# Pairwise bilinear products: four output chunks a tile in a ring of two instead of eight in a ring of four

## What was changed

A tile has four chunks (118, 125, 133 and 120 pairs) in a ring of two buffers; the SBUF for it is about the same. In the first and the last tile each chunk is stored in two parts, so that transfers there are about as large as before; the first part of a chunk signals on a semaphore of its own. The counting semaphores that several steps shared are replaced by one for each step (`proj_ready[t]`, `unit_read[t]`), each bank of matrices or group of embeddings; TensorE waits for a group only at the first step that needs it. The order of the steps on each engine is unchanged.

```diff
-OUT_RING = 4
-CHUNKS = 8
+OUT_RING = 2
+CHUNKS = 4
+EDGE_PARTS = 2
...
+    edge_parts = []
+    for ts, n in zip(chunks, chunk_pairs):
+        part_of = {t: (first_pair[t] - first_pair[ts[0]] + sizes[t] // 2) * EDGE_PARTS // n for t in ts}
+        edge_parts.append([[t for t in ts if part_of[t] == k] for k in range(EDGE_PARTS)])
...
-        def wait_chunk_free(eng, r, b, c):
+        def wait_chunk_free(eng, r, b, c, last):
             if not is_first(r, b) or c >= OUT_RING:
                 eng.wait_ge(stored[c % OUT_RING], ((2 * r + b) * (CHUNKS // OUT_RING) + c // OUT_RING) * 16)
+            if is_first(r, b) and c >= OUT_RING:
+                eng.wait_ge(edge_stored[c % OUT_RING], c // OUT_RING * 16)
+            elif is_first(*before(r, b)) and c < OUT_RING:
+                eng.wait_ge(edge_stored[c % OUT_RING], CHUNKS // OUT_RING * 16)
+            elif last and c >= OUT_RING:
+                eng.wait_ge(edge_stored[c % OUT_RING], (CHUNKS + c) // OUT_RING * 16)
...
-                    on_dve, on_pool = products_before(r, b, ts[-1] + 1)
-                    sp.wait_ge(product_ready, on_dve)
-                    if any(relieved(r, b, t) for t in ts):
-                        sp.wait_ge(relief_ready, on_pool)
-                    sp.dma_start(out_rows[s, :, cols(first_pair[ts[0]], chunk_pairs[c])],
-                                 out_chunk[:, c % OUT_RING, cols(0, chunk_pairs[c])]).then_inc(stored[c % OUT_RING], 16)
+                    for part in (edge_parts[c] if last or is_first(r, b) else [ts]):
+                        sp.wait_ge(unit_read[max(t for t in part if not relieved(r, b, t))], s + 1)
+                        if any(relieved(r, b, t) for t in part):
+                            sp.wait_ge(relief_ready, relieved_before(r, b, part[-1] + 1))
+                        n = sum(sizes[t] for t in part)
+                        at = first_pair[part[0]] - first_pair[ts[0]]
+                        done = stored if part[-1] == ts[-1] else edge_stored
+                        sp.dma_start(out_rows[s, :, cols(first_pair[part[0]], n)],
+                                     out_chunk[:, c % OUT_RING, cols(at, n)]).then_inc(done[c % OUT_RING], 16)
...
             def project(r, b, t, last_tile):
                 s = 2 * r + b
-                kept = group_event(r, b, needs_group[t]) + 1
+                if t == 0 or needs_group[t] > needs_group[t - 1]:
+                    pe.wait_ge(group_kept[needs_group[t]], s + 1)
                 if is_first(r, b):
-                    kept = max(kept, event_of[("w", (first_pair[t] + sizes[t] - 1) // W_PAIRS)] + 1)
-                pe.wait_ge(bank_kept, kept)
-                if t >= UNITS or not is_first(r, b):
-                    user = (r, b, t - UNITS) if t >= UNITS else (*before(r, b), t - UNITS + NS)
-                    on_dve, on_pool = products_before(*user)
-                    if relieved(*user):
-                        pe.wait_ge(relief_copied, on_pool + 1)
-                    else:
-                        pe.wait_ge(product_ready, on_dve + 1)
+                    pe.wait_ge(w_bank_kept, needs_w[t])
+                if t >= UNITS:
+                    pe.wait_ge(unit_read[t - UNITS], s + 1)
+                elif not is_first(r, b):
+                    pe.wait_ge(unit_read[t - UNITS + NS], s)
...
-                last.then_inc(proj_ready, 1)
+                last.then_inc(proj_ready[t], 1)
...
-                    dve.wait_ge(proj_ready, s * NS + t + 1)
+                    dve.wait_ge(proj_ready[t], s + 1)
...
-                    last.then_inc(product_ready, 1)
+                    last.then_inc(unit_read[t], 1)
```

More of the change, by code:

```diff
@@ L64, in bilinear_interaction @@
     OUT_PAIRS = max(chunk_pairs)
+    edge_parts = []
+    for ts, n in zip(chunks, chunk_pairs):
+        part_of = {t: (first_pair[t] - first_pair[ts[0]] + sizes[t] // 2) * EDGE_PARTS // n for t in ts}
+        edge_parts.append([[t for t in ts if part_of[t] == k] for k in range(EDGE_PARTS)])
     relief = [t for t in range(NS) if t % RELIEF_EVERY == 0 and len(steps[t]) == 1]
-    ND, NR = NS - len(relief), len(relief)
+    NR = len(relief)
     NG = F // TURNED
@@ L105, in bilinear_interaction @@
     assert all(chunks) and all(set(chunks[c]) - set(relief) for c in range(CHUNKS))
+    assert EDGE_PARTS == 2 and all(set(part) - set(relief) for parts in edge_parts for part in parts)
     assert event_of[("v", NG)] == len(first_events) - 1 == NW + NG
@@ L142, in bilinear_interaction @@
         v_loaded = [sem(f"v_loaded{b}") for b in range(2)]
[L143 to L147, removed]
+        w_bank_turned = sem("w_bank_turned")
+        w_bank_kept = sem("w_bank_kept")
+        group_turned = [sem(f"group_turned{g}") for g in range(NG)]
+        group_kept = [sem(f"group_kept{g}") for g in range(NG)]
+        proj_ready = [sem(f"proj_ready{t}") for t in range(NS)]
+        unit_read = [sem(f"unit_read{t}") for t in range(NS)]
         relief_ready = sem("relief_ready")
         stored = [sem(f"stored{k}") for k in range(OUT_RING)]
+        edge_stored = [sem(f"edge_stored{k}") for k in range(OUT_RING)]
         block = ctx.enter_context(nc.Block())
@@ L166, in order, with relieved_before @@
                     if not (last and kind == "v" and n == NG)]
[L168 to L172, removed]
         def relieved(r, b, t):
             return t in relief and not is_first(r, b)
[L177 to L182, removed]
-        def wait_chunk_free(eng, r, b, c):
+        def relieved_before(r, b, t):
+            return (2 * r + b - 1) * NR + sum(n < t for n in relief)
+        def wait_chunk_free(eng, r, b, c, last):
             if not is_first(r, b) or c >= OUT_RING:
                 eng.wait_ge(stored[c % OUT_RING], ((2 * r + b) * (CHUNKS // OUT_RING) + c // OUT_RING) * 16)
+            if is_first(r, b) and c >= OUT_RING:
[4 more added lines that the diff above has]
+                eng.wait_ge(edge_stored[c % OUT_RING], (CHUNKS + c) // OUT_RING * 16)
         def in_chunk(t):
@@ L219, in _ @@
                 sp.wait_ge(stored[k], 16 * TILES * CHUNKS // OUT_RING)
+                sp.wait_ge(edge_stored[k], 16 * 2 * CHUNKS // OUT_RING)
         @block.tensor
@@ L225, in turn_w @@
                 pe.wait_ge(w_loaded[k % W_STAGES], 16 * (k // W_STAGES + 1))
-                pe.wait_ge(bank_kept, event_of[("w", k)])
+                if k > 0:
+                    pe.wait_ge(w_bank_kept, k)
+                g = max(g for kind, g in first_events[:event_of[("w", k)]] if kind == "v")
+                pe.wait_ge(group_kept[g % NG], 1 + g // NG)
                 for m in range(W_ROWS // 2):
@@ L231, in turn_w @@
                                             w_stage[rows, k % W_STAGES, cols(2 * m, 2)], identity[rows, rows])
-                last.then_inc(bank_turned, 1)
+                last.then_inc(w_bank_turned, 1)
             def turn_group(r, b, g):
@@ L238, in turn_group @@
                     if g > 0:
-                        pe.wait_ge(bank_kept, group_event(r, b, g))
+                        pe.wait_ge(group_kept[g - 1], 1)
+                        pe.wait_ge(w_bank_kept, sum(kind == "w" for kind, _ in first_events[:event_of[("v", g)]]))
                 elif is_first(*before(r, b)) and g == 0:
-                    pe.wait_ge(bank_kept, group_event(r, b, g))
+                    pe.wait_ge(group_kept[NG - 1], 1)
+                    pe.wait_ge(w_bank_kept, NW)
                 for k in range(TURNED):
@@ L246, in turn_group @@
                                             v[b][batch, cols(g * TURNED + k, 2)], identity[batch, batch])
-                last.then_inc(bank_turned, 1)
+                last.then_inc(group_turned[g], 1)
             def project(r, b, t, last_tile):
                 s = 2 * r + b
-                kept = group_event(r, b, needs_group[t]) + 1
+                if t == 0 or needs_group[t] > needs_group[t - 1]:
+                    pe.wait_ge(group_kept[needs_group[t]], s + 1)
                 if is_first(r, b):
-                    kept = max(kept, event_of[("w", (first_pair[t] + sizes[t] - 1) // W_PAIRS)] + 1)
-                pe.wait_ge(bank_kept, kept)
-                if t >= UNITS or not is_first(r, b):
-                    user = (r, b, t - UNITS) if t >= UNITS else (*before(r, b), t - UNITS + NS)
-                    on_dve, on_pool = products_before(*user)
-                    if relieved(*user):
-                        pe.wait_ge(relief_copied, on_pool + 1)
-                    else:
-                        pe.wait_ge(product_ready, on_dve + 1)
+                    pe.wait_ge(w_bank_kept, needs_w[t])
[3 more added lines that the diff above has]
+                    pe.wait_ge(unit_read[t - UNITS + NS], s)
                 if turn_after.get(t) == NG and not last_tile:
@@ L297, in keep_w @@
             def keep_w(k):
-                act.wait_ge(bank_turned, event_of[("w", k)] + 1)
+                act.wait_ge(w_bank_turned, k + 1)
```

(26 more changed lines are left out.)

## The computation

```python
PAIRS = list(combinations(range(32), 2))          # 496 pairs
v_i = feature_emb[:, idx_i, :]                    # feature_emb: (2048, 32, 64)
v_j = feature_emb[:, idx_j, :]
proj = jnp.einsum('bpd,ped->bpe', v_i, W)         # W: (496, 64, 64)
return proj * v_j                                 # (2048, 496, 64)
```

## Baseline

| what | value |
|---|---|
| time, median of 3 runs | 700.74 us |
| profiled execution: time, span of the core | 701.89 us, 698.6 us |
| busy: PE, VectorE, GpSimd, ScalarE | 558.7, 471.0, 283.1, 214.0 us |
| moved in all | 285.25 MB, mean 408 GB/s |
| written to HBM | 260.05 MB |
| packets | 25365 |

### Its profile

The page is one execution under the profiler, slowest core; times in us unless marked ns, Lnnn a source line. Parts: engine busy times, 40 slices in busy tenths (PEclk is TensorE's granted clock), DMA queues, the critical chain, the costliest instruction groups (busy, mean ns, idle before and its releaser), DMA issues.

```text
span 698.6 us, 11478 instructions
## 1 busy us (share of the span) xinstructions
PE 558.7 (80%) x4216; PEld 310.6 (44%) x4216; DVE 471.0 (67%) x586; ACT 214.0 (31%) x246; POOL 283.1 (41%) x158
## 2 busy tenths in 40 slices
PE   5989896977869888796977969788696887869781
PEld 3445453534436344453534536344453534536351
DVE  2869775866757767575766857667485866757771
ACT  3443232322323323232322323223232322323220
POOL 0002544443443544444443444544344443444550
PEclk9999999999999999999998999999899999999995
DMA  9999999999999999999999999999999999999995
GB/s 321 414 417 382 406 428 432 433 420 429 423 418 412 387 430 413 431 425 394 429 395 432 388 413 426 414 427 388 427 410 384 431 427 428 392 417 426 413 420 230
DMA packets 25365, 285.25 MB, mean 408 GB/s; under 512 B 2816, under 2 KB 2816, under 8 KB 7040
## 3 DMA queue, kind: packets, MB, share of 16 engines
q1 hardware_dynamic: 23760, 282.08, 97.2%
q10 hardware_dynamic: 1584, 2.88, 1.1%
HBM read 24.90 MB, written 260.05 MB: 408 GB/s over the span
## 4 chain that ended last, share of the span: by engine, by line
issue 46%; POOL 36%; PE 8%; DMA 5%; ACT 1%; POOLq 1%; DVE 1%; SPq 0%; DVEq 0%; ACTq 0%
POOL out_chunk L350 36%; PE proj L270 6%; DMA out_dram<-out_chunk 4%; PE turned L230 2%; DMA w_stage<-w_dram 1%; ACT w_turned L300 1%; DVE out_chunk L380 1%; POOLq L347 1%; PE turned L245 1%; ACT s_turned L309 0%; ACT out_chunk L317 0%; SPq L213 0%; POOLq L359 0%; DVEq L121 0%; SPq L194 0%
## 5 line engine op out<-in xcount | busy, mean ns | idle before, releaser
L270 PE MATMUL proj<-w_turned,s_turned 64*128 64x320 f32 (+15 forms) x2944 | 528.6, 493 | 113.9 <-DVE out_chunk L380 78.1
L380 DVE TENSOR_TENSOR out_chunk<-proj,v 128x832 f32<-128x832 f32 (+11 forms) x586 | 471.0, 845 | 213.9 <-DMA out_dram<-out_chunk 118.4
L350 POOL TENSOR_TENSOR out_chunk<-out_chunk,v 128x640 f32<-128x640 f32 (+7 forms) x150 | 282.2, 1882 | 397.3 <-ACT out_chunk L317 397.3
L270 PEld LDWEIGHTS proj<-w_turned,s_turned 64*128 64x128 f32 x2944 | 264.6, 197 | 320.1 <-DVE out_chunk L380 144.2
L317 ACT COPY out_chunk<-proj 128x640 f32<-128x640 f32 (+7 forms) x150 | 135.8, 905 | 375.3 <-DMA out_dram<-out_chunk 201.4
L309 ACT COPY s_turned<-turned 128x1024 f32<-128x1024 f32 x64 | 65.1, 1018 | 66.7 <-PE turned L245 66.7
L245 PEld LDWEIGHTS turned<-identity,v 64*128 64x128 f32 x1024 | 43.4, 140 | 29.8 <-issue 24.8
L245 PE MATMUL turned<-identity,v 64*128 64x64 f32 x1024 | 43.3, 224 | 5.5 <-DMA v<-emb_dram 5.4
L300 ACT COPY w_turned<-turned 128x512 f32<-128x512 f32 x31 | 18.2, 587 | 22.8 <-PE turned L230 22.8
L230 PEld LDWEIGHTS turned<-identity,w_stage 64*128 64x128 f32 x248 | 12.0, 147 | 23.2 <-issue 21.9
L230 PE MATMUL turned<-identity,w_stage 64*128 64x64 f32 x248 | 15.0, 242 | 5.8 <-ACT s_turned L309 2.2
## 6 DMA issues: line engine op xcount, KB each, us to landing
out_dram<-out_chunk SPq DMA_DIRECT2D x32, 2112.0 KB, 15.2
out_dram<-out_chunk SPq DMA_DIRECT2D x16, 2240.0 KB, 14.7
out_dram<-out_chunk SPq DMA_DIRECT2D x16, 2016.0 KB, 14.4
out_dram<-out_chunk SPq DMA_DIRECT2D x16, 1952.0 KB, 18.0
out_dram<-out_chunk SPq DMA_DIRECT2D x16, 1888.0 KB, 16.8
out_dram<-out_chunk SPq DMA_DIRECT2D x16, 1824.0 KB, 17.5
out_dram<-out_chunk SPq DMA_DIRECT2D x16, 1728.0 KB, 14.7
v<-emb_dram SPq DMA_DIRECT2D x15, 1024.0 KB, 17.2
```

The costliest lines, as they stand in the source:

```text
L270: last = pe.matmul(proj[:, t % UNITS, half, at * HD:(at + n) * HD], s_turned[rows, window // TURNED, window % TURNED, :], w_turned[rows, p ...
L350: nc.gpsimd.tensor_tensor(chunk, chunk, v[b][:, padded(j, n)], ALU.mult).then_inc(relief_ready, 1)
L380: last = nc.vector.tensor_tensor(by_parity(out_chunk[:, c % OUT_RING, to:to + n * D]), proj[:, t % UNITS, :, at * HD:(at + n) * HD], by_pa ...
```

## On the chip

The kernel now needs 5.9% more time.

The kernel takes 740.97 us (median of four runs, 740.66 to 742.04) against 699.65 us before. The ratio is 1.0593, 95% interval 1.0568 to 1.0618: 41 us slower. The forecast of 722 us had the direction; the loss came out about twice as large.

What follows compares the result with a forecast made beforehand. The prediction took the stores to bound the kernel; about 2 us of idle a tile over 14 middle tiles, 28 us, less some 6 us for a better transfer rate, gave 722 us, range 690 to 746.

Steps and rivals of the forecast that it cites:

- The stores bound the kernel.: Whole kernel before: the main queue's packets fill 97.2% of the engines' span; a middle tile takes 41.50 us at 413 GB/s.
- The engines would idle 1.3 to 2.3 us in the third chunk.: Middle tiles: 9.9 us of computing plus 1 to 2 us of transfer start, against the second chunk's 9.6 us store.
- The other chunks about fit.: Last chunk: 9.0 us computing beside 10.2 us store, about even; second fits barely beside first's 9.0 us store; embedding load covers first.
- A better transfer rate gives back 6 us.: Stores with longer rows and fewer, larger transfers: some 6 us saved in all, an estimate.
- The sum: About 2 us a tile over 14 middle tiles, 28 us, less some 6 us for transfer rate: result 722 us.
- The edge tiles hardly move: First and last tile: they keep stores in halves, so their time was to hardly change.

## Review

### Why the prediction was half right

**The main cause.** The stores set the pace of this kernel. With two buffers of some 124 pairs, a buffer is refilled only while the other's single store runs, and its own store starts only when all of it is computed. For the third of a tile's four chunks that takes longer than the other store lasts, so the DMA engines run dry: they were idle for 48.9 us of the execution instead of 11.2 us, 38 of the 42 us by which the profiled span grew. In the thirteen tiles from 93.30 to 679.84 us it was 3.1 us a tile. Three runs tie the time to this. Two buffers of 124 pairs put into the old kernel, and nothing else, took 750.7 us. Storing every chunk of the changed kernel in halves, so that transfers start earlier, took 717.8 us instead of 741.0. Halving the work of the third chunk, with all stores as they were, took 719.0 us.

**"The stores bound the kernel."** Held: a tile before took 41.50 us with a DMA share of 1.00, and wherever the share fell after the change, time was lost.

**"The engines would idle 1.3 to 2.3 us in the third chunk."** The right place and mechanism, but too small: 3.1 us a tile on average, 2.4 us in one looked at closely and 4.0 us in a longer one. The term was 9.9 us of computing plus 1 to 2 us of start, less 9.6 us of the other store. Start and store were sized well: 0.4 to 0.5 us pass from the last packet of the store that frees the buffer to its landing and 0.8 us from the next store's issue to its first packet, 1.2 to 1.3 us together, and the second chunk's packets (4.10 MB) took 9.5 us of every engine. The computing was sized less well. From the release to the store's issue it was 10.14 us in one tile and 11.4 us in the other, where TensorE's granted clock in the stretch was 0.71 (0.84 in the first). The sum is then 10.1 + 1.2 - 9.5 = 1.8 us and 11.4 + 1.3 - 9.5 = 3.2 us, beside 1.9 and 3.0 us in which no engine had a packet in work. That the sixteen engines end one store and begin the next at different moments adds the rest, 0.5 to 1 us, for which the forecast had no term.

**"The other chunks about fit."** Held as long as the third sets the pace: the DMA share in their windows was 0.99 to 1.03. When the third chunk's work was halved, the chain moved to the buffer of the second and fourth chunk, and 20 us of loss stayed.

**"A better transfer rate gives back 6 us."** This step failed. Packets were in work for 691 us after and 687 us before for the same 285 MB: rows of 31 KB instead of 16 KB move no faster. The third chunk's store, alone on the engines, moved 428 GB/s, and so did a stretch without the embedding load before the change; a middle tile's mean fell from 413 to 386 with the gap in it. The Trainium skill ("DMA: Bandwidth & Descriptors", section "Rules for kernel authors") asks for at least 1 MiB in a DMA for full bandwidth; the stores of before, 1728 to 2240 KB, were already past that, and the trace agrees that nothing was left to gain.

**The sum.** Forecast were 28 us of idle less 6; the trace has 38 us more idle and 4 us more packet time. So the loss came out about twice as large as forecast: 10 us because the engines idled for longer, 10 us because the gain in rate did not come. "The edge tiles hardly move" did not quite hold either: in the last 40.2 us the engines were idle for 2.8 us instead of 8.8. What the forecast did not price, the own semaphores, gives 2.4 us: with them alone, on eight chunks in a ring of four, the kernel took 696.8 us against 699.3.

**Where the slack went.** From 696.8 us (own semaphores, buffers of 62 pairs stored and freed one by one) to 717.8 us when two halves are stored apart but freed together: 21 us for the late release, of which 8 us show as idle engines and 14 us as packets that take longer, by a way that stays open. From there to 741.0 us when the middle tiles' halves are also stored together: 23 us for the late start.

### What to carry to other kernels

Where stores set the pace as in this kernel, a ring at constant memory is better cut into more, smaller buffers, as long as the transfers stay large enough; here 2 MB was. Before making buffers fewer, check for each chunk that computing it plus the fixed cost of a store (start and landing, 1.2 to 1.6 us here) is less than the stores that run meanwhile; the tightest chunk decides, not the mean. In the chain of waits such a loss shows as a circle of compute and store through one and the same buffer, with a period as long as a tile.

### What the runs showed of the hardware

After the waits for buffers TensorE ran at a lower clock just where it was needed. It projects ahead into its three units and then stands still with VectorE. After a wait of VectorE of 5.75 us for the store the third chunk ran with a granted clock of 0.71, after 5.18 us in a later tile with 0.84: partly at the lower of its two levels, 1.2 GHz. In the first case the granted clock is 1.00 up to 308.5 us, 0.50 from 309.0 to 315.5 us and 1.00 again from 316.0; TensorE had no matmul from 304.0 to 309.5. The same 36 matmuls of the chain took 7.98 us in the first case and 6.70 us in the second. VectorE's rows of the timeline and one of the chain, kernel after:

```profile
308.64 1.69 DVE L392 TENSOR_TENSOR out_chunk<-proj,v 128x704 f32<-128x704 f32 x2 [5.75 <-DMA out_dram<-out_chunk]
...
577.82 1.69 DVE L392 TENSOR_TENSOR out_chunk<-proj,v 128x704 f32<-128x704 f32 x2 [5.18 <-DMA out_dram<-out_chunk]
```

```profile
309.58 7.98 PE proj L282 x36
```

Over the execution the mean clock fell from 0.953 to 0.918. The low clock follows the waits for buffers and comes with longer computing behind them; no run held the clock up by itself, so its share of the 41 us is not known.
